# A graph network's edge lists laid out in tiles of 125 rows, with gathers of 125 to 128 rows

## The diff under test

The edges are laid out in tiles of 125: 400 chunks of 4 tiles; partitions 125 to 127 of each tile are filled with a node that no edge uses. The nodes are padded to 100 blocks, in 20 groups of 5. The gathers of the five passes take 125, 127, 126, 125 and 128 rows each, and the matmuls and element-wise operations on them 125. The scatter-adds take 125 rows. The tables of sums have 104 blocks in place of 99.

```diff
+    RT = A["dst_rows"].shape[2] // 4
...
-    GB = 7
+    GB = 5
...
-    sums = [dram(f"sum{k}", [NP + P, MW]) for k in range(NT)]
+    SB = NB + 4
+    sums = [dram(f"sum{k}", [SB * P, MW]) for k in range(NT)]
...
                                     pool.indirect_dma_start(
-                                        gathered[c][:, j, :], None, table,
-                                        bass.IndirectOffsetOnAxis(ap=index[c // HC][:, t:t + 1], axis=0),
+                                        gathered[c][0:rows_a_gather, j, :], None, table,
+                                        bass.IndirectOffsetOnAxis(ap=index[c // HC][0:rows_a_gather, t:t + 1], axis=0),
                                     ).then_inc(rows_gathered[c], 16)
 
...
-                                    mm = pe.matmul(chunk_sum[c % PB][0:F, 0:WIN], gathered[c][:, j, 0:F],
-                                                   onehot[c % OH][:, j, :], start=(j == 0), stop=(j == 3))
+                                    mm = pe.matmul(chunk_sum[c % PB][0:F, 0:WIN], gathered[c][0:RT, j, 0:F],
+                                                   onehot[c % OH][0:RT, j, :], start=(j == 0), stop=(j == 3))
...
-                                    dve.tensor_tensor(gathered[c][:, :, 0:F], gathered[c][:, :, 0:F],
-                                                      attr[c // HC][:, c % HC, :].rearrange("p (j f) -> p j f", f=F),
+                                    dve.tensor_tensor(gathered[c][0:RT, :, 0:F], gathered[c][0:RT, :, 0:F],
+                                                      attr[c // HC][0:RT, c % HC, :].rearrange("p (j f) -> p j f", f=F),
                                                       ALU.add).then_inc(attr_added, 1)
...
-        edge_pass(0, table_l0, TW, A["src"], None)
+        edge_pass(0, table_l0, TW, A["src"], None, rows_a_gather=RT)
...
-            HB = (4, 3)
+            HB = (3, 2)
...
-        edge_pass(1, table_l1, F, src_rel, edge_scale, rows_too=True)
+        edge_pass(1, table_l1, F, src_rel, edge_scale, rows_too=True, rows_a_gather=P - 1)
...
-            edge_pass(2, table_l2, F, A["src"], other_end, logits_too=(k == 1), last_too=(k == 2), own_too=(k == 3))
+            edge_pass(2, table_l2, F, A["src"], other_end, logits_too=(k == 1), last_too=(k == 2), own_too=(k == 3),
+                      rows_a_gather=(P - 2, RT, P)[k - 1])
...
                                     sums[(c % 2) * 4 + j],
-                                    bass.IndirectOffsetOnAxis(ap=index[c // HC][:, t:t + 1], axis=0),
-                                    summed[c % 4][:, j, :], None, compute_op=ALU.add,
+                                    bass.IndirectOffsetOnAxis(ap=index[c // HC][0:RT, t:t + 1], axis=0),
+                                    summed[c % 4][0:RT, j, :], None, compute_op=ALU.add,
                                 ).then_inc(scattered[c % 2][j // 2], 16)
...
-    NB = -(-N // (14 * P)) * 14
-    NCH = -(-E // (8 * 512)) * 8
-    more_n, more_e = NB * P - N, NCH * 512 - E
+    RT = 125
+    NCH = -(-E // (8 * 4 * RT)) * 8
+    NB = NCH // 4
+    more_n, more_e = NB * P - N, NCH * 4 * RT - E
+    assert more_n >= 0
...
-        return edges(a, fill).reshape(NCH, P, 4).transpose(1, 0, 2).reshape(P, NCH * 4)
+        return tiles(edges(a, fill), fill).transpose(1, 0, 2).reshape(P, NCH * 4)
+
+    def tiles(a, fill=0):
+        a = a.reshape((NCH, RT, 4) + a.shape[1:])
```

More of the change, by code:

```diff
@@ L148, in gnn_program @@
             src_part = sb(ctx, "src_part", [P, T], i32)
-            rows = sb(ctx, "rows", [CG, 4, 512], i32)
+            rows = sb(ctx, "rows", [CG, 4, 4 * RT], i32)
             base_b = sb(ctx, "base_b", [P, NCH])
@@ L173, in _ @@
                     pool.memset(accT[:, :], 0.0).then_inc(made, 1)
+                    pool.memset(src_type[:, :], 0.0).then_inc(made, 1)
                     pool.iota(spare[:, :], pattern=[[0, 1]], base=NP, channel_multiplier=1,
@@ L263, in edge_pass @@
         def edge_pass(layer, table, width, index_dram, scale_col, rows_too=False, logits_too=False, last_too=False,
-                      own_too=False):
+                      own_too=False, rows_a_gather=P):
             LS = 4
@@ L317, in edge_pass @@
                 if last_too:
-                    ZB = max(z for z in range(1, 34) if (NB + 1) % z == 0)
+                    ZB = max(z for z in range(1, 34) if SB % z == 0)
                     zeros = sb(ctx, "zeros", [P, ZB, MW])
@@ L712, in _ @@
                             for k in range(NT):
-                                for i, b in enumerate(range(0, NB + 1, ZB)):
-                                    done = (k * ((NB + 1) // ZB) + i) * NCH // (NT * ((NB + 1) // ZB))
+                                for i, b in enumerate(range(0, SB, ZB)):
+                                    done = (k * (SB // ZB) + i) * NCH // (NT * (SB // ZB))
                                     act.wait_ge(sum_ready, CPS + done)
-                                    act.dma_start(sums[k].rearrange("(p b) f -> p b f", b=NB + 1)[:, b:b + ZB, :],
+                                    act.dma_start(sums[k].rearrange("(p b) f -> p b f", b=SB)[:, b:b + ZB, :],
                                                   zeros[:, :, :]).then_inc(zeros_stored, 16)
@@ L721, in _ @@
                                           ).then_inc(zeros_stored, 16)
-                            act.wait_ge(zeros_stored, (NT * ((NB + 1) // ZB) + 1) * 16)
+                            act.wait_ge(zeros_stored, (NT * (SB // ZB) + 1) * 16)
                     if own_too:
@@ L743, in _ @@
                                     act.wait_ge(rows_gathered[c], s * 64 + 64 + old)
-                                    act.activation(src_type[:, bass.ds(q * 4, 4)], gathered[c][:, :, F],
+                                    act.activation(src_type[0:RT, bass.ds(q * 4, 4)], gathered[c][0:RT, :, F],
                                                    ACT.Copy).then_inc(type_kept, 1)
                                     act.wait_ge(attr_added, q + 1 + CPS)
-                                    act.activation(gathered[c][:, :, 0:F], gathered[c][:, :, 0:F],
+                                    act.activation(gathered[c][0:RT, :, 0:F], gathered[c][0:RT, :, 0:F],
                                                    ACT.Relu).then_inc(relu_done, 1)
@@ L2009, in cols @@
     def cols(a, fill=0):
-        return edges(a, fill).reshape(NCH, P, 4).transpose(1, 0, 2).reshape(P, NCH * 4)
+        return tiles(edges(a, fill), fill).transpose(1, 0, 2).reshape(P, NCH * 4)
+    def tiles(a, fill=0):
+        a = a.reshape((NCH, RT, 4) + a.shape[1:])
+        return _np.pad(a, [(0, 0), (0, P - RT)] + [(0, 0)] * (a.ndim - 2), constant_values=fill)
     src_e, dst_e = edges(src, N), edges(dst, N)
@@ L2019 @@
         "dst": cols(dst, N),
-        "dst_rows": dst_e.reshape(NCH // 4, 4, 512),
-        "src_lines": src_e.reshape(NCH, P, 4).transpose(0, 2, 1).reshape(NCH, 512),
-        "dst_lines": dst_e.reshape(NCH, P, 4).transpose(0, 2, 1).reshape(NCH, 512),
-        "attr48": edges(edge_attr_48).reshape(NCH, P, 4 * F),
-        "ea_t": edges(edge_attr_40).reshape(NCH, P, 2, 2, R).transpose(0, 2, 4, 3, 1).reshape(NCH, 2 * R, 256),
+        "dst_rows": dst_e.reshape(NCH // 4, 4, 4 * RT),
+        "src_lines": tiles(src_e, N).transpose(0, 2, 1).reshape(NCH, 512),
+        "dst_lines": tiles(dst_e, N).transpose(0, 2, 1).reshape(NCH, 512),
+        "attr48": tiles(edges(edge_attr_48)).reshape(NCH, P, 4 * F),
+        "ea_t": tiles(edges(edge_attr_40)).reshape(NCH, P, 2, 2, R).transpose(0, 2, 4, 3, 1).reshape(NCH, 2 * R, 256),
         "edge_type": cols(edge_type_8),
```

## The program it belongs to

```python
h = relu(layernorm(x))
x = x + (1 + eps) * h + segment_sum(relu(h[src] + edge_attr_48), dst)              # layer 0
h = relu(layernorm(x))
h1 = relu(einsum('ni,rij->nrj', h, weight1) + bias1); h2 = einsum('nrj,rjo->nro', h1, weight2)
x = x + relu(segment_sum(h2[src, rel_type] * norm, dst) + bias2)                   # layer 1
h = relu(layernorm(x))
prop = lambda t: segment_sum(w[:, None] * t[src], dst)                             # layer 2, three times
x = x + t0 @ W[0] + t1 @ W[1] + t2 @ W[2] + t3 @ W[3] + bias
h = relu(layernorm(x))
gate = silu(edge_attr_40 @ W1.T + b1) @ W2.T + b2 + adapt_logit(src, dst)
msg = gate * h[dst] * (cutoff(distance) * node_vec[dst])[:, None]
x = x + layernorm(h + segment_sum(msg, src) / segment_sum(node_vec[dst], src))     # layer 3
```

## The kernel as it stood

| | us |
|---|---|
| time, median of two runs | 13718.2 |
| span of the profiled execution | 13683.8 |
| GpSimd (POOL) busy | 10118.5 (74%) |
| VectorE (DVE) busy | 6295.1 (46%) |
| TensorE matmul (PE) busy | 6224.8 (45%) |
| ScalarE (ACT) busy | 1228.8 (9%) |

### Its profile

How to read it: one execution, slowest core, us unless ns; L and a number is a source line. 1 busy time by engine, 2 the same in 40 slices (tenths; PEclk the granted TensorE clock), 3 DMA queues, 4 the chain that set the end, 5 groups by cost and what they waited for, 6 DMA issues and landing times. The chain is left out here.

```text
span 13683.8 us, 182277 instructions
## 1 busy us (share of the span) xinstructions
PE 6224.8 (45%) x35034; PEld 4844.0 (35%) x35034; DVE 6295.1 (46%) x26056; ACT 1228.8 (9%) x3248; POOL 10118.5 (74%) x9529
## 2 busy tenths in 40 slices
PE   3444447444444555666333334444444444444441
PEld 2333335333333454555222223333334333333331
DVE  6666665565655555554222223222224333333335
ACT  1111113000001000001000001000001222222221
POOL 6777771777775777775777775777775888888886
PEclk9655557555555878776555555555555555555555
DMA  2222222333333333443111111111112555555554
GB/s 65 40 42 41 41 40 69 79 78 78 79 78 67 83 83 83 84 84 74 30 30 30 30 30 30 20 20 20 20 20 48 97 97 104 96 100 100 96 104 103
DMA packets 989359, 860.12 MB, mean 63 GB/s; under 512 B 625389, under 2 KB 854696, under 8 KB 963496
## 3 DMA queue, kind: packets, MB, share of 16 engines
q0 software_dynamic: 476672, 235.83, 17.3%
q1 hardware_dynamic: 485964, 584.12, 14.4%
q10 hardware_dynamic: 26430, 37.63, 0.8%
HBM read 754.66 MB, written 102.14 MB: 63 GB/s over the span
## 5 line engine op out<-in xcount | busy, mean ns | idle before, releaser
L428 POOL DMA_INDIRECT gathered_p<-table_l,index_p x7840 | 7523.6, 960 | 2493.8 <-issue 2346.5
L473 PE MATMUL chunk_sum_p<-onehot_p,gathered_p 128*48 128x128 f32 x15680 | 3581.9, 406 | 4782.5 <-issue 3780.3
L473 PEld LDWEIGHTS chunk_sum_p<-onehot_p,gathered_p 128*48 128x48 f32 x15680 | 2723.9, 188 | 5496.5 <-issue 4330.0
L1513 POOL DMA_INDIRECT sum<-summed_p,row_index_p x1568 | 2467.4, 1574 | 520.7 <-issue 467.5
L520 DVE TENSOR_TENSOR accT_p<-accT_p,chunk_sum_p 48x128 f32 x1960 | 544.9, 278 | 3858.4 <-PE chunk_sum_p L473 3827.5
L617 DVE TENSOR_SCALAR onehot_p<-iota_p,rel_col_p,other_end_p 128x128 f32<-128x128 f32 x4704 | 1349.0, 362 | 51.2 <-issue 34.4
L1534 PE MATMUL hid_ps_p<-attr_t_p,filter_w_p 80*96 80x256 f32 x784 | 452.3, 681 | 942.9 <-DMA attr_t_p<-in_ea_t 937.7
L1684 DVE TENSOR_TENSOR msg_p<-msg_p,msg_part_p 128x196 f32<-128x196 f32 x392 | 142.6, 364 | 1344.2 <-ACT msg_part_p L1625 1344.0
L1554 PE MATMUL gate_ps_p<-filter_w_p,hidden_p 97*128 97x96 f32 x1568 | 456.0, 446 | 560.0 <-ACT hidden_p L1594 559.6
L556 DVE SCALAR_TENSOR_TENSOR junk_p<-iota_p,src_type_p,pairs_p 128x119 f32<-128x119 f32 x1568 | 435.7, 333 | 414.7 <-PE pairs_p L500 412.9
L500 PE MATMUL pairs_p<-window_p,turned_hot_p 128*128 128x119 f32 x3136 | 620.8, 359 | 0.0
(11 more groups left out here) (189 smaller groups left out, 5929.1 us busy)
## 6 DMA issues: line engine op xcount, KB each, us to landing
gathered_p<-table_l,index_p POOLq DMA_INDIRECT x7840
line_p<-in_src_lines SPq DMA_DIRECT2D x392, 256.0 KB, 3.3
line_p<-in_dst_lines SPq DMA_DIRECT2D x392, 256.0 KB
dst_b_p<-in_dst_lines SPq DMA_DIRECT2D x98, 1024.0 KB
src_b_p<-in_src_lines SPq DMA_DIRECT2D x98, 1024.0 KB, 8.2
attr_p<-in_attr SPq DMA_DIRECT2D x98, 384.0 KB, 3.4
attr_t_p<-in_ea_t SPq DMA_DIRECT2D x98, 320.0 KB, 4.2
sum<-summed_p,row_index_p POOLq DMA_INDIRECT x1568, 3.2
```

What stands on the lines that cost most here:

```text
L428: pool.indirect_dma_start(gathered[c][:, j, :], None, table, bass.IndirectOffsetOnAxis(ap=index[c // HC][:, t:t + 1], axis=0),).then_inc(r ...
L473: mm = pe.matmul(chunk_sum[c % PB][0:F, 0:WIN], gathered[c][:, j, 0:F], onehot[c % OH][:, j, :], start=(j == 0), stop=(j == 3))
L1513: pool.indirect_dma_start(sums[(c % 2) * 4 + j], bass.IndirectOffsetOnAxis(ap=index[c // HC][:, t:t + 1], axis=0), summed[c % 4][:, j, :], ...
```

## On the chip

The edit cost 31.8% of the run time.

The changed kernel takes 18073.8 us (median of two runs) where the kernel before took 13718.2: 1.318 times as long, 95% interval 1.314 to 1.322. The profiled execution spans 18073.6 us.

The account below looks back on a forecast made before the run. GpSimd's queue was taken to bound the kernel. More transfers at old prices gave 14003 us; part of the savings from fewer rows and from sharing by engines led to 13910 us, range 13250 to 14080.

Parts of the forecast that it names:

- GpSimd's queue sets the pace: Edge passes: gathers and scatter-adds on GpSimd fill 13005 of 13684 us; savings by matmuls or VectorE are off the path.
- 2% more transfers and blocks at the old price each: Whole kernel: 8000 gathers and 1600 scatter-adds add 265 us, the remaining time perhaps 20, giving 14003 us.
- Fewer rows in each transfer: GpSimd's indirect DMAs: if time went fully by rows, gathers lose 108 us and scatter-adds 59, giving 13836 us; part expected.
- If 125 rows went to 5 engines, 127 to one and 126 to 14: Gathers: 8 packets less in the mean at 5.5 ns each, 43 ns off a gather, giving 13660 us; given a third.
- The rule for spreading the rows: Indirect DMAs: rows are shared among as many engines as the largest divisor up to 16 of the outer size.
- The strongest way to the other side: Gathers: engine share is a larger part of 960 ns than packets tell; 85 ns off each gives 13320 us, 2.9% faster.
- The chance of 0.33 on a kernel slower by over 2%: Whole kernel: 0.33 for slower by over 2%, beside 0.37 for within 2% and 0.3 for faster by over 2%.

## Afterwards

### Why the prediction was wrong

The forecast was 13910 us (13250 to 14080), a small loss; measured were 18074 us.

**The main cause.** GpSimd's indirect DMAs bound the kernel, before and after, and their time on GpSimd goes by the rows divided by k, the largest divisor of the row count up to 16. The same number of entries (rows to be moved, or small writes that fill a list up) is written for each of the 16 DMA engines. 128 rows make 8 entries an engine, 126 make 9, 125 make 25, 127 make 127. Medians of a gather: 944, 996, 1209 and 2548 ns; of a scatter-add with 128 and 125 rows: 1561 and 1981 ns. With the gathers alone put back to 128 rows the kernel took 14681 us, 3393 less; with the scatter-adds put back as well 14012 us, 668 less again; the layout in tiles of 125 that is left then costs 301 us over the kernel before (ratio 1.0216, 1.0199 to 1.0233). These three make up the 4360 us. The one pass of 127 rows has the largest part: 1600 x (2548 - 947) ns = 2562 us, 947 ns being the median that pass had with 128 rows in the changed layout. By the same reckoning the two passes of 125 have 3200 x (1209 - 946) ns = 842 us and that of 126 has 80 us. The sum of 3484 is a little over the 3393 measured. Most of the difference is that the mean gather lies some 18 ns above the median at 128 rows and only 10 above it with the changed counts; by the means, 1391 and 964 ns, GpSimd's busy time fell by 3416 us.

**Point by point.**

- *GpSimd's queue sets the pace, and matmuls and VectorE are off the path.* Right. Of 4390 us of added span 4320 are added GpSimd busy time, and with each gather at 2.55 us the next still starts 0.30 us after it.
- *2% more transfers and blocks at the old price each give 14003 us.* Right: with all indirect DMAs at 128 rows in the new layout the kernel took 14012 us, 301 more than the kernel before on the same chip where the prediction added 285.
- *Fewer rows in each transfer save up to 167 us, in proportion.* Wrong in sign for these counts. Fewer rows help only where each engine gets fewer: 112 rows took 934 ns against 944 for 128. From 128 to 126 rows the gather grew by 52 ns.
- *If 125 rows went to 5 engines, 127 to one and 126 to 14, packets would fall by 8 a gather and save 43 ns.* This step failed, and nearly all of the miss comes from it: the row counts cost 3393 and 668 us, and the forecast was 4164 us too low. The rule for spreading the rows was named, with the right numbers of engines, and it holds here by the packets and bytes (416 = 16 x (25 + 1) packets for a scatter-add of 125 rows). Its price had the wrong sign. Packets did not fall from 32 to 24 a gather but rose to 54 in the mean (48, 112, 32, 48 and 32 in the five passes), and the time did not go by them: 126 rows make 32 packets as 128 do and take 52 ns more. The price came from comparing a gather with a scatter-add, 614 ns for 112 packets, two kinds of transfer that differ in more than packets. It took fewer engines to mean fewer packets, whereas each of the 16 gets as many entries as the busiest one. And it made the packet the unit of cost: with three quarters of each row left out, a gather of 127 rows made 48 packets in place of 112 and took 2547 ns against 2548. Nor was it a wait for a DMA engine: the first gather of 127 rows took 2.58 us on GpSimd before any of its packets began. What the time goes by is the entries of the longest list, 13 ns each.
- *The strongest way to the other side was a faster kernel, 13320 us.* The range allowed for engine sharing only as a gain. No case was given to a long share on few engines making GpSimd's own work longer, which is where the time went. The chance of 0.33 on a kernel slower by over 2% had no mechanism named for it, and the range ended at 14080 us.

**What would have shown it beforehand.** The kernel before has only 128-row transfers, so its trace could not price a row count. It did hold a hint: 16 x (8 + 1) = 144 packets for a scatter-add of 128 rows can be read as 8 entries and one closing write for each of 16 engines, and then the question is what the 8 becomes. The formula fitted to the changed kernel, 881 ns and 13.1 ns for each entry of a list and 39 ns less where k is 16, forecast five other row counts in the layout of before within 1% (934, 2362, 1640, 1290 and 979 ns for 112, 113, 118, 124 and 120 rows), so this part is tested and not only fitted.

**What stays open.** How many lists hold real data is shown by the sizes of the packets; which DMA engine has which list is not recorded. How GpSimd's 13 ns for an entry is spent, and why k = 16 is 39 ns cheaper than the line through the others, was not tried. An entry of a scatter-add costs about twice as much, from few counts, and one of them lies 60 ns off the line.

### What to carry to other kernels

For an indirect DMA issued by GpSimd, look at the row count's largest divisor up to 16, not at the row count (112 to 128 rows were tried here): keep the rows of a transfer a multiple of 16, and pad to it with spare rows, because 128 rows with three of them wasted (944 ns) are cheaper than 125 (1209 ns) and much cheaper than 127 (2548 ns). Counts with a divisor just under 16 cost little: 120 rows (k = 15) took 979 ns and 126 (k = 14) 996. When such transfers bound the kernel, one more row or one less in a slice can cost more than any layout saves, so price the slice by a run of its own before building a layout on it. When a rule says how work is shared out, ask for the longest share and who must write it, not only for the number of sharers.

### What the runs showed of the hardware that was not expected

- The idle engines' lists are filled up. The scatter-adds of 113, 112, 120 and 124 rows had 652 packets each in the mean, which is 16 x (m + 1) with m = 113, 7, 8 and 31; without the filling they would have about as many packets as rows, 117, and 16 more.
- An entry of an accumulating scatter costs GpSimd 26 ns (from 31 to 113 entries, 2200 to 4330 ns), one of a gather 13 ns (1290 to 2362 ns between the same counts).
- Some VectorE instructions last until the gather that GpSimd is working on has ended. VectorE's line view, by form, for the one-hot matrices of the second pass, in the changed kernel and in the one with all gathers at 128 rows:

```profile
L620 DVE TENSOR_SCALAR onehot_p<-iota_p,rel_col_p,edge_scale_p 128x128 f32<-128x128 f32 x1600 | 735.7, 706 | 239.4 <-issue 225.5 <-DVE to_row_p L541 14.0
```

```profile
L620 DVE TENSOR_SCALAR onehot_p<-iota_p,rel_col_p,edge_scale_p 128x128 f32<-128x128 f32 x1600 | 454.8, 353 | 248.9 <-issue 234.9 <-DVE to_row_p L541 12.9 <-PE chunk_sum_p L476 1.1
```

One takes 706 ns in the mean beside gathers of 2548 ns and 353 beside gathers of 947. (They overlap one another, so the busy time grew less, from 454.8 to 735.7 us.) The mean hides what happens: the medians are 341 and 339 ns, and the growth is in the 378 of the 1600 that last over 0.6 us, up to 2.1 us. Each of these began while a gather ran and ended 24 to 109 ns after that gather. Of the 374 that began 0.5 to 2.0 us into a gather 370 are among them, and of the 321 that began in its first 0.4 us none. VectorE is off the path in this pass, so this cost no time here; what the two engines contend for was not tried.
